# A deformable-convolution and mixture-of-experts block on one core: gates and spreads in two row tiles, sample sums on GpSimd, one store on GpSimd's queue, and new orders

### What is the reference?

```python
x = x + dcn_v2(ln_over_channels(x))          # deformable 3x3 convolution
t = tokens(x)                                # 1024 tokens of 64 features
t = t + moe(ln_over_features(t))             # top 2 of 8 experts
x = from_tokens(t)

# dcn_v2: om = conv3x3(x, w_off) + b_off     (27 maps: 9 offsets y, 9 offsets x, 9 masks)
#   sampled[c,k,h,w] = bilinear(x, y + kh - 1 + off_y, x + kw - 1 + off_x) * sigmoid(mask)
#   out = einsum('bckhw,ock->bohw', sampled, w_dcn)
# moe: logits = xf @ Wg + bg; top_w, top_i = top_k(logits, 2); top_w = softmax(top_w)
#   out = sum over e of w_dense[:, e] * (gelu(xf @ W1[e] + b1[e]) @ W2[e] + b2[e])
```

### Which lines change?

- WARM is 9 instead of 12; there are no fillers but early4 after xnT0.
- **Gates**: wg is loaded twice, into both halves of the partitions, and the two token tiles of an image are multiplied in different row halves, into different banks of a pair of banks.
- **Spreads**: the transposed weights and sel stand twice, in rows 0 to 15 and 32 to 47 (wd_hl is widened threefold for that, with the middle 16 as padding). A step sp now makes two pairs of experts in two row tiles, into two banks; a step ss copies both at once. GpSimd makes sel with four selects instead of two.
- **Sums**: GpSimd adds the samples o_sb to the first expert output in a new step ya0.0 (ya1.0), and Fa multiplies only ya.
- **Stores**: the three DMAs that write image 3's hats move from SP to GpSimd (step dw3, in its order ahead of rstdt0 and sel0).
- **Banks of O**: bank_y or bank_o.
- The four orders and HOMES are new. fold is made before the first statistics.

```diff
-WARM = 12
+WARM = 9
+SECOND = 32
+GATE_ROWS = SECOND + 2 * E
 PE_ORDER = (
-    "xnT0 early3 V0.1 conv0 V0.0 omT0 early1 xnT1 early2 xnT2 early2 conv1 V1.0 omT1 conv2 T0 xnT3 T1 omT2 T2 conv3 M0 hT2.1 hT2.0 T3 V1.1 T4 T5 V3.1 T6 omT3 "
-    "T7 M1 T8 V2.1 T9 M2 T10 T11 V2.0 T12 oT0 T13 M3 T14 hT3.0 early5 T15 T16 hT3.1 T17 M4 M5 V3.0 oT1 M6 M7 xT0 xT1 gate0 H0.0.0 H0.0.1 "
-    "M8 H0.1.0 wdT0 H0.1.1 oT2 sp0.1 H0.2.0 O0.0 M9 H0.2.1 sp0.0 sp0.2 H0.3.0 M10 O0.1 M11 xT2 oT3 O0.2 H0.3.1 late3 xT3 sp0.3 gate1 "
-    "H1.0.0 H1.0.1 O0.3 H1.1.0 wdT1 H1.1.1 O1.0 H1.2.0 sp1.0 sp1.3 H1.2.1 sp1.1 sp1.2 H1.3.0 O1.1 H1.3.1 O1.2 Fa0 O1.3 Fa1 F0 F1 "
+    "xnT0 early4 conv0 xnT1 omT0 V0.0 conv1 V1.1 xnT2 omT1 V0.1 conv2 T0 xnT3 T1 omT2 T2 V2.0 conv3 M0 T3 hT2.0 T4 hT2.1 T5 omT3 T6 T7 "
+    "V1.0 T8 M1 T9 M2 T10 hT3.0 T11 T12 oT0 T13 hT3.1 T14 M3 T15 M4 T16 xT0 T17 V2.1 M5 V3.0 oT1 M6 M7 xT1 V3.1 H0.0.0 gate0 M8 "
+    "H0.0.1 H0.1.0 M9 H0.1.1 oT2 wdT0 H0.2.0 M10 sp0.1 sp0.0 O0.0 M11 H0.2.1 oT3 H0.3.0 O0.1 xT2 xT3 H0.3.1 gate1 O0.2 H1.0.0 "
+    "H1.0.1 O0.3 H1.1.0 H1.1.1 wdT1 H1.2.0 H1.2.1 O1.0 H1.3.0 sp1.0 O1.1 sp1.1 H1.3.1 O1.2 Fa0 O1.3 F0 Fa1 F1 "
 ACT_ORDER = (
...
+    "xpl0 xfl0 om0 xpl1 xfl1 vs0.0 abs0 tanhm0 om1 vs1.1 xpl2 xfl2 om2 vs0.1 E0 abs1 E2 xpl3 E1 abs2 tanhm2 om3 xfl3 vs2.0 E3 "
+    "hs2.0 E4 hs2.1 tanhm1 E8 abs3 tanhm3 E10 E11 hs3.0 hs3.1 E15 xs0 E16 E17 vs2.1 osv1 selr0 xs1 vs3.1 g0.0.0.0 g0.0.0.1 osv2 "
+    "tanhd0 g0.0.1.0 g0.0.1.1 g0.1.0.0 g0.1.0.1 g0.1.1.0 g0.1.1.1 wts0 g0.2.0.0 g0.2.0.1 ss0.0 osv3 g0.2.1.0 g0.2.1.1 g0.3.0.0 "
...
 DVE_ORDER = (
...
+    "stats0 sums0 xn0 stats1 xpu0 xn1 base0 xpu1 pos0 dist0 xn2 xn3 relu0 haty0 xpu2 pos1 first0 first1 dist1 first2 xpu3 relu1 "
+    "pos2 pr1.0 dist2 pr1.1 relu2 haty2 pr2.0 pr2.1 E5 haty1 pos3 E6 dist3 pr3.0 E7 pr3.1 relu3 pr4.0 E9 haty3 pr4.1 osv0 pr5.0 "
+    "E12 vs1.0 E13 pr5.1 E14 st0 lna0 pd6 pd7 st1 vs3.0 lna1 pd8 top0 pd9 idx0 wd0 pd10 st2 pd11 ss0.1 lna2 st3 tmp0.0 lna3 "
+    "tmp0.1 top1 tmp0.2 idx1 wd1 tmp0.3 ss1.0 tmp1.0 ss1.1 tmp1.1 tmp1.2 tmp1.3 fin0 fin1 "
 POOL_ORDER = (
-    "rstd0 rstd1 sel0 rstdt0 rstdt1 rstdt2 rstdt3 ya0.1 ya0.2 ya1.1 ya1.2 "
+    "rstd0 rstd1 dw3 rstdt0 sel0 rstdt1 rstdt2 rstdt3 ya0.0 ya0.1 ya0.2 ya1.0 ya1.1 ya1.2 "
...
+        def write_rows(engine, b):
+            i = b - DIRECT
+            engine.wait_ge(*saved(hrow_saved, f"hs{b}.0"))
+            for c in range(2):
+                engine.dma_start(rows[i, c, :, 0:TAPS - 1, :].rearrange("x k t -> k x t"), hrow[:, c, :]).then_inc(rows_written[i], 16)
+            engine.wait_ge(*saved(hrow_saved, f"hs{b}.1"))
+            engine.dma_start(rows[i, :, :, TAPS - 1, :].rearrange("c x t -> x c t"), hrow_last[:, :, :]).then_inc(rows_written[i], 16)
...
-                for i, row in enumerate((0, -E)):
+                for i, row in enumerate((0, -E, -SECOND, -SECOND - E)):
...
+                    if j == 0:
+                        for i in range(2):
+                            pool.wait_ge(*saved(o_saved, f"osv{2 * h + i}"))
+                        so_far = o_sb[:, 2 * h:2 * h + 2, :].rearrange("p i t -> p (i t)")
                     else:
                         pool.wait_ge(ya_ready, upto(f"ya{h}.{j - 1}"))
+                        so_far = ya[:, h, :]
+                    pool.tensor_tensor(ya[:, h, :], so_far, tmp[:, h, j, :], ALU.add).then_inc(ya_ready, 1)
...
+                            rows = slice(j * C, (j + 1) * C)
+                            first = j * 512 + (i - 2 * b) * E
+                            last = pe.matmul(two_banks(step)[:, first:first + E], x2s[rows, i, j * P:(j + 1) * P], wg_sb[rows, :],
+                                             start=True, stop=True)
...
+                    for q in range(2):
+                        rows = slice(q * SECOND, q * SECOND + 2 * E)
+                        last = pe.matmul(two_banks(step)[:, q * 512:(q + 1) * 512], sel[rows, 2 * i + q, :], wt[rows, h, :], start=True, stop=True)
+                    last.then_inc(spread_done, 1)
...
-                    for part in (o_sb[:, 2 * b:2 * b + 2, :], ya[:, b, :].rearrange("p (i t) -> p i t", i=2)):
-                        for i in range(2):
-                            pe.matmul(misc(step)[i * O:(i + 1) * O, 0:HW], fold[:, :], part[:, i, :], start=(part.tensor is o_sb), stop=False)
+                        pe.matmul(misc(step)[i * O:(i + 1) * O, 0:HW], fold[:, :], ya[:, b, i * HW:(i + 1) * HW], start=True, stop=False)
```

More of the change, by code:

```diff
@@ L64 @@
     'p': (
-        "xnT0 conv0 xnT1 conv1 omT1 xnT3 conv3 hT2.1 omT3 oT0 oT1 xT0 gate0 wdT0 sp0.1 sp0.0 oT3 sp0.3 wdT1 sp1.3 sp1.2 "
-        "Fa0 "
+        "xnT0 xnT1 xnT2 xnT3 hT2.0 omT3 oT0 oT1 xT1 oT2 xT2 Fa1 "
+    ),
+    'c': (
+        "conv0 omT0 conv1 omT1 conv2 omT2 conv3 hT2.1 hT3.0 hT3.1 xT0 wdT0 oT3 xT3 wdT1 Fa0 "
     ),
     'h': (
[L69 to L72, removed]
+        "V0.0 V1.1 V0.1 V2.0 V1.0 V2.1 V3.0 V3.1 gate0 H0.0.1 H0.1.1 sp0.1 H0.3.0 H0.3.1 H1.0.0 H1.1.0 H1.2.0 H1.3.0 "
+        "H1.3.1 "
     ),
     1: (
-        "T0 T2 T4 T8 T11 T12 T14 T16 "
+        "T0 T2 T4 T7 T9 T10 T12 T14 T15 T16 "
     ),
     0: (
-        "T1 T3 T5 T6 T7 T9 T10 T13 T15 T17 "
+        "T1 T3 T5 T6 T8 T11 T13 T17 "
+    ),
+    'o': (
+        "O0.1 O0.2 O0.3 O1.0 O1.2 "
     ),
     't': (
-        "H0.0.1 H0.1.1 H0.2.1 H1.0.0 H1.1.0 H1.2.0 H1.3.0 "
+        "H0.0.0 H0.1.0 H0.2.0 sp0.0 H0.2.1 gate1 H1.0.1 H1.1.1 H1.2.1 sp1.0 sp1.1 "
+    ),
+    'y': (
+        "O0.0 O1.1 O1.3 "
     ),
@@ L206, in t_bank, with y_bank @@
             return taps_ps[:, BANK[step] * 512:BANK[step] * 512 + 512]
+        def y_bank(step):
+            return {"y": bank_y, "o": bank_o}[BANK[step]] if BANK[step] in ("y", "o") else t_bank(step)
         def two_banks(step):
@@ L262, in _ @@
                 sp.dma_start(wdcn[half * C:(half + 1) * C, :, :], w_dcn).then_inc(ld_wdcn, 16)
-            sp.dma_start(wg_sb[:, :], wg).then_inc(ld_wg, 16)
+            for half in range(2):
+                sp.dma_start(wg_sb[half * C:(half + 1) * C, :], wg).then_inc(ld_wg, 16)
             sp.dma_start(bg_bc[:, :], bg.partition_broadcast(P)).then_inc(ld_bias, 16)
@@ L271, in _ @@
                 i = b - DIRECT
[L272 to L276, removed]
+                if b == DIRECT:
+                    write_rows(sp, b)
                 sp.wait_ge(rows_written[i], 48)
@@ L465, in make_sums @@
                 last.then_inc(fold_ready, 1)
+            def make_sums():
+                dve.wait_ge(pool_const, 2)
                 for q in range(P // OMG):
@@ L534, in top_two @@
                 half = slice(tiles[0], tiles[-1] + 1)
-                chained(dve.tensor_tensor(logit[:, half, :], misc(f"gate{h}")[:, 0:2 * NT * E].rearrange("p (j m) -> p j m", m=E),
-                                          bg_bc[:, :].unsqueeze(1).broadcast_to([P, 2 * NT, E]), ALU.add))
+                gates = two_banks(f"gate{h}")[:, :].rearrange("p (j f) -> p j f", j=NT)[:, :, 0:2 * E]
+                chained(dve.tensor_tensor(logit[:, half, :].rearrange("p (i j) m -> p i j m", j=NT), gates.rearrange("p j (i m) -> p i j m", i=2),
+                                          bg_bc[:, :].unsqueeze(1).unsqueeze(1).broadcast_to([P, 2, NT, E]), ALU.add))
                 for t in tiles:
@@ L789, in _ @@
                 elif kind == "gate":
-                    take(BANK[step], (diff_ready, upto(f"top{b}")))
-                    pe.wait_ge(ld_wg, 16)
+                    take_two(step, (diff_ready, upto(f"top{b}")))
+                    pe.wait_ge(ld_wg, 32)
                     for i in (2 * b, 2 * b + 1):
@@ L801, in _ @@
                     for t in range(2 * NT):
-                        last = pe.transpose(misc(step)[0:2 * E, t * P:(t + 1) * P], wd_hl[:, 2 * NT * b + t, :].bitcast(F32), ident[:, :])
+                        rows = wd_hl[:, 2 * NT * b + t, :, :].rearrange("p n e -> p (n e)").bitcast(F32)
+                        last = pe.transpose(misc(step)[0:GATE_ROWS, t * P:(t + 1) * P], rows, ident[:, :])
                     last.then_inc(wdT, 1)
                 elif kind == "sp":
-                    h, j = n
-                    take(BANK[step], saved(spread_saved, f"ss{h}.{j}"))
+                    h, i = n
+                    take_two(step, saved(spread_saved, f"ss{h}.{i}"))
                     pe.wait_ge(sel_ready, 1)
                     pe.wait_ge(wt_ready, upto(f"wts{h}"))
-                    pe.matmul(misc(step)[:, :], sel[:, j, :], wt[:, h, :], start=True, stop=True).then_inc(spread_done, 1)
+                    for q in range(2):
+                        rows = slice(q * SECOND, q * SECOND + 2 * E)
+                        last = pe.matmul(two_banks(step)[:, q * 512:(q + 1) * 512], sel[rows, 2 * i + q, :], wt[rows, h, :], start=True, stop=True)
+                    last.then_inc(spread_done, 1)
                 elif kind == "H":
@@ L823, in _ @@
                     h, j = n
-                    take("y", (tmp_ready, upto(f"tmp{h}.{j}")))
```

(3 more changed lines are left out.)

54 lines of the change are left out of this document (26 added, 28 removed), and 11 rows, old and new, of tables (ACT_ORDER, DVE_ORDER).

### What did one profiled run look like?

The page is one execution under the profiler, slowest core; times in us unless marked ns, Lnnn a source line. Parts: engine busy times, 40 slices in busy tenths (PEclk is TensorE's granted clock), DMA queues, the critical chain, the costliest instruction groups (busy, mean ns, idle before and its releaser), DMA issues.

```text
span 103.2 us, 1760 instructions
## 1 busy us (share of the span) xinstructions
PE 95.0 (92%) x600; PEld 53.4 (52%) x600; DVE 69.3 (67%) x190; ACT 42.7 (41%) x85; POOL 13.6 (13%) x25
## 2 busy tenths in 40 slices
PE   4999899599889989899899999999999999999990
PEld 4994556457656568665484344254447332423340
DVE  4459999989569999999699448185485610842241
ACT  5014562875612402021119982651118773764000
POOL 4202800000000002200200020000253000004400
PEclk9999999999999999999999999999999999999999
DMA  2649000000329999610799997000000000000003
GB/s 80 178 86 393 37 0 10 0 0 0 114 55 293 298 303 299 190 43 19 174 273 244 251 252 181 0 10 0 0 0 0 0 0 0 0 0 0 6 0 102
DMA packets 5208, 10.04 MB, mean 97 GB/s; under 512 B 1168, under 2 KB 2384, under 8 KB 5200
## 3 DMA queue, kind: packets, MB, share of 16 engines
q1 hardware_dynamic: 5056, 9.83, 34.1%
q10 hardware_dynamic: 144, 0.10, 0.3%
HBM read 9.07 MB, written 0.85 MB: 96 GB/s over the span
## 4 chain that ended last, share of the span: by engine, by line
PE 54%; DVE 27%; issue 8%; ACT 4%; POOL 3%; DVEq 0%; POOLq 0%; ACTq 0%
PE bank_y L831 14%; PE hid_ps L819 9%; PE taps_ps L819 7%; DVE at L501 5%; PE bank_y L682 5%; PE bank_o L773 4%; PE taps_ps L747 3%; DVE a_sb L513 3%; DVE a_sb L632 3%; DVE dist L474 2%; ACT a_sb L382 2%; POOL rs L300 2%; DVE xn L582 2%; DVE hats L484 2%; DVE v_sb L625 1%
## 5 line engine op out<-in xcount | busy, mean ns | idle before, releaser
L773 PE MATMUL bank_o<-a_sb,v_sb 128*64 128x256 f32 x144 | 17.6, 384 | 0.0
L831 PE MATMUL bank_y<-hid,w_sb 128*64 128x512 f32 x64 | 15.4, 603 | 0.0
L300 POOL TENSOR_TENSOR rs<-ve,power 128x2 f32<-128x2 f32 (+1 forms) x6 | 5.5, 912 | 65.2 <-DVE ve L528 58.3
L773 PEld LDWEIGHTS bank_o<-a_sb,v_sb 128*64 128x64 f32 x144 | 9.9, 136 | 7.4 <-issue 3.6
L423 ACT ACTIVATE hid<-hid_ps,b_col 128x512 f32<-128x512 f32 x18 | 11.4, 682 | 4.2 <-PE hid_ps L819 4.1
L659 DVE SCALAR_TENSOR_TENSOR tmp<-bank_y,b_col,spread 128x512 f32<-128x512 f32 x8 | 6.0, 748 | 10.6 <-PE bank_y L831 7.8
L747 PE MATMUL taps_ps<-ident,at 128*128 128x128 f32 x72 | 11.1, 282 | 2.0 <-ACT a_sb L382 1.2
L423 ACT ACTIVATE hid<-taps_ps,b_col 128x512 f32<-128x512 f32 x14 | 9.0, 679 | 6.4 <-PE taps_ps L819 6.4
L682 PE MATMUL bank_y<-ident 128*128 128x128 f32 x50 | 9.5, 354 | 1.5 <-POOL power L306 1.5
L747 PEld LDWEIGHTS taps_ps<-ident,at 128*128 128x128 f32 x72 | 7.7, 141 | 5.9 <-ACT a_sb L382 2.1
L513 DVE TENSOR_TENSOR a_sb<-spread_hats 128x1536 f32<-128x1536 f32 x6 | 10.5, 1748 | 0.0
(11 more groups left out here) (135 smaller groups left out, 113.8 us busy)
## 6 DMA issues: line engine op xcount, KB each, us to landing
spread_hats<-hat_rows SPq DMA_DIRECT2D x18, 384.0 KB, 7.6
w_sb<-in_w SPq DMA_DIRECT2D x2, 512.0 KB, 4.1
hat_rows<-hrow SPq DMA_DIRECT2D x4, 128.0 KB
wdcn<-in_w_dcn SPq DMA_DIRECT2D x2, 144.0 KB, 3.1
xc<-in_x_ch SPq DMA_DIRECT2D x1, 256.0 KB, 4.7
out<-xc SPq DMA_DIRECT2D x2, 128.0 KB, 1.8
xt<-in_x_tok SPq DMA_DIRECT2D x1, 192.0 KB, 2.4
woff<-in_w_off ACTq DMA_DIRECT2D x1, 96.0 KB, 2.4
```

The source lines that it names most:

```text
L300: pool.tensor_tensor(dst, src, power[:, 0:src.shape[1]], ALU.pow).then_inc(ready, 1)
L773: last = pe.matmul(bank_o[st * O:(st + 1) * O, 0:HW], v_sb[:, img, st, k, :], a_sb[:, slot % A_RING, st, :], start=(k == 0), stop=(k == TA ...
L831: last = pe.matmul(bank_y[O * half:O * half + O, :], w2_sb[:, j + PAIRS * half, c, :], hid[:, (PAIRS * h + j) % H_RING, half, c, :], start ...
```

### What were the times without the change?

| | us |
|---|---|
| median of 3 runs | 104.63 |
| lowest, highest | 104.17, 104.89 |
| profiled execution | 105.1 |
| its span | 103.2 |

### Faster or slower?

Run time went down by 7.1%.

The changed kernel takes 98.0 us (median of 4 runs, 97.13 to 99.54), the one before 104.4 beside it; the ratio is 0.929 (95% interval 0.923 to 0.936). A second comparison gave 97.04 (7 runs) against 104.18, ratio 0.932 (0.928 to 0.935). The sign and the places were right, the size too small. The profiled execution took 98.75 us with a span of 96.1; the other spans in these two comparisons are 95.0 to 96.6.

A forecast was written before the change was run, and what follows sets the result against it. Bound: load latency before 17 us, TensorE and VectorE in lockstep to xT1, then TensorE alone. −4.2 to xT1, −2.2 last stage, +0.65 charge make −5.75 us: 98.9 us, range 97.2 to 102.4.

The forecast's parts named there:

- The last stage: From xT1 to F1's end: work leaving TensorE, less new waits, takes 48.74 us to 46.5, −2.2 us.
- GpSimd against VectorE: Middle: sel0's selects could hold pd6 and pd7; one meeting that reaches the path is charged 0.65 us.
- the middle's −2.75: From first2 to xT1: 1.2 us filler, 0.7 for V3.1 moved behind xT1, 0.85 of TensorE's 3.1 us idle.
- the start's −1.45: Up to the end of first2: fewer fillers and earlier statistics end it at 17.45 against 18.9, 1.45 us gained.
- image 3's rows: Three DMAs writing image 3's hats move from SP to GpSimd's queue, 0.46 to 1.35 us each; no time change taken.
- T9's wait: Middle: TensorE waits 0.8 us at T9 for product 3.1; the range's low end takes this wait as absent.
- 1.2 filler: Middle: early5's ten weight loads run 1.20 us on TensorE; removing them was counted as 1.2 us gained.
- the F part: End of the last stage: two o_sb sums go from TensorE to GpSimd, −0.43 us at Fa0 and −0.22 behind O1.3.
- Rival B: Middle stays locked: gains of start and filler become waits at the two tap banks; 101.7 us, chance 0.18.
- C: Last stage: row tiles don't overlap, so spreads and gates gain nothing; 100.7 us, chance 0.06.
- A: GpSimd's DMA queue is dear: at 3.0 us per DMA rstdt0 is 4.7 us late; 103.6 us, chance 0.09.
- S: Same queue, slower than before: from 3.7 us per DMA all gain is lost; 106.6 us at 4.0, chance 0.07.

### Why was the forecast right and where it failed?

The forecast was 1.8 us too high. Its mechanism held (work leaves TensorE in the last stage, the start is carried to the end, the middle gets new hand-overs); what failed are terms of its sum. The last stage, put at −2.2, is worth −3.25 once no transfer is waited for; the charge of +0.65 for GpSimd against VectorE was never paid; the middle's −2.75 was −3.10, with a wrong split; and the start's −1.45 was −2.04 against the profiled execution. One term erred the other way: image 3's rows, put at 0, cost 1.2 us of TensorE's waits in the profiled run. The low end of the range let go only the charge, T9's wait and 0.25 for the spreads, so it left no room for an error of the placing or for work that got shorter by its neighbours.

- **Start, −1.45.** It was −2.04 (first2 ends at 16.86 for 18.90). The 0.59 between them lie in my placing: first0 starts at 14.31, not 14.6, and from there to the end of first2 it takes 2.55 us, not the 2.85 that I kept from an order in which pos1 stood among them. The 0.45 of sel0 beside xn2 is part of the 1.45. But 18.90 is the end of first2 in one execution: with the quicker filler it is 17.94, and from there the gain is 1.08. I had taken one start for the start of every run. That the start is carried whole is shown twice: 1.0 us to 1.0 by early selects, and 2.42 to 2.57 by the old start.
- **Middle beyond the start, −2.75.** It was −3.10. The waits came where I had placed them: T9 0.67 (I said 0.8), T15 0.38 (0.6 with M4), M5 0.47 (0.7). But the split failed, and that the total is near is partly luck: "1.2 filler" was wrong as a term. early5 had filled a wait for VectorE, and taking it away alone gains nothing. I take it that its time could be had only since three tap copies had left VectorE; no run puts just those back. I had counted TensorE's work off a path that VectorE set.
- **GpSimd against VectorE, +0.65.** The meeting took place (selects 1378 ns each for 684) and was off the path.
- **Image 3's rows, 0.** The right value for GpSimd's own time: 1.96 us for three DMAs, inside my bounds of 0.46 to 1.35 each. Wrong for the transfer. "The readers for pd9 are ready long before lna1" took no account of the stores' own time: 7.73 us, beside nine reads of 384 KB, so that the readers leave at 43.00 and pd9 starts at 50.71 behind a wait for them. And "SP loses nothing" would have been wrong for the stores left there: behind those reads on SP the last takes 11.00 us and the kernel is 1.3 us dearer. What remains in the changed kernel, 1.2 us of TensorE's waits in the profiled run, hid part of the gain of the last stage.
- **Last stage, −2.2.** It was −1.89 with that wait and −3.25 without (stores ahead of the reads); that the first is near the forecast is luck. Against the trace without it: V3.1 +0.64 for +0.70; late3 and xT2's wait −1.0 as said; gates −0.42 each for −0.35; spreads −1.4 for −1.1 (eight steps take 2.95 us up to the next step, now 1.52); the F part −0.87 for −0.65; the waits at xT3 and H1.2.1 0.42 and 0.14 for 0.4 and 0.15. About −0.55 was in no term: eight H steps that now stand beside another H or a gate last 0.93 to 0.96 us up to the next step's start, where the others last 1.06, and before there were two such. M and O steps take 0.25 more than before, also in no term. These add up to −3.24.

Together: 0.6 in the start, 0.35 in the middle, 0.65 for the charge, less 0.3 lost in the last stage, give the 1.3 from the forecast's 5.75 to the 7.03 of the profiled executions. The lowest spans of the two kernels, 102.2 and 95.0, are 7.2 apart, and that sum is another: 1.08 of the start, 3.10 of the middle, which leaves about 3.0 for the last stage, nearly what it has without the DMA wait. So seen from the quicker runs the start was not too small a term; the last stage and the charge were what was missing. Rival B fell with the old start, C with the one-tile runs, A and S with the timeline. What stays open is why the wait for the reads differs from run to run, and why the first fillers run at one pace or the other.

### What carries over to other kernels?

Before counting filler as time to be won, look at what the next real instruction waits for: filler in a wait comes free only when the waiting ends earlier. A small store whose readers wait should be issued ahead of big transfers, not only from an idle engine; the time from issue to landing in the trace is the price, not the issue. Where an instruction is longer in the trace than its twin elsewhere, the neighbour that stretched it is a term of its own once it moves. And where the runs of one kernel differ by 1 us, look which of them the trace is of before taking a stage's gain from it.
